# A recommendation tower on one core: the MLP's dense features as one banded pass, a reordered prologue, and rotated rows sent one item earlier

### What does this kernel compute?

```python
e = jnp.stack([tbl_0[ids[:, 0]], ..., tbl_38[ids[:, 38]]], axis=1)      # 2048 x 39 x 16
for idx, (W, b) in enumerate(params):                                   # three layers, 128 maps each
    z = jax.nn.relu(jnp.einsum('bhd,bkd,hks->bsd', x0, xk, W) + b[None, :, None])
    if idx != n_layers - 1:
        half = z.shape[1] // 2
        xk = z[:, :half, :]
        direct.append(z[:, half:, :])
    else:
        direct.append(z)
logit = jnp.sum(jnp.concatenate(direct, axis=1), axis=-1)               # 2048 x 256
h = jnp.concatenate([logit, dense_ctx], axis=1)                         # + 16 dense features
h = jnp.maximum(h @ W_top1 + b_top1, 0.0)                               # 272 -> 512
h = jnp.maximum(h @ W_top2 + b_top2, 0.0)                               # 512 -> 256
y = h @ W_top3                                                          # 256 -> 1
```

### What does the change do?

`BANDS` puts the dense features, and their weights, at partitions 0, 32 and 64 of one zero-filled operand of 80 partitions. One matmul over it adds three products: high by high, low features by high weights, and high features by low weights. The operand lies in the buffer `hi`, whose slots for the MLP are moved; its loads start a chunk earlier, and ScalarE and VectorE round and subtract it before the MLP. In the prologue the spread of the first tile goes by quarters as their gathers land, the subtraction for `w_lo` waits for the last gather, and the first rotated rows come in three groups where they came in two. In every later chunk the rotated rows are sent at item 2 of ScalarE's list, where they were sent at item 3.

```diff
-ROT_PLACE = 3
+ROT_PLACE = 2
+BANDS = (0, 32, 64)
+BANDED = 80
...
-        dense_sb = once[0:DENSE, 0:B]
-        wt1_sb = once[:, B:B + 2 * H1].rearrange("p (k m) -> p k m", k=2)
+        dense_in = x0rot[0:BANDED, 2:6, :].rearrange("p a n -> p (a n)")
+        wt1d_in = x0rot[0:BANDED, 6, :]
+        dense_st = hi[0:BANDED, 0:2, :, :].rearrange("p a b n -> p (a b n)")
+        wt1d_st = hi[0:BANDED, 2, 0, :]
+        wt1_sb = once[:, 0:2 * H1].rearrange("p (k m) -> p k m", k=2)
-        wt1d_sb = x0rot[0:DENSE, 2, 0:H1]
...
-        logit_hi, logit_lo = hi[:, 0, :, :], lo[:, 0, :, :]
-        hidden_hi, hidden_lo = (x[:, 2:4, :, :].rearrange("p a b n -> p (a b) n") for x in (hi, lo))
+        logit_hi, logit_lo = hi[:, 3, :, :], lo[:, 0, :, :]
+        hidden_hi = hi[:, 4:6, :, :].rearrange("p a b n -> p (a b) n")
+        hidden_lo = lo[:, 2:4, :, :].rearrange("p a b n -> p (a b) n")
...
-            groups = ((0, 2, s_rot_start), (2, T0 - 2, s_rot)) if start else ((0, T0, s_rot),)
+            groups = ((0, T0, s_rot),)
+            if start:
+                groups = ((0, 2, s_rot_start), (2, 2, s_rot_next), (4, T0 - 4, s_rot))
...
+            sp.wait_ge(s_prod, upto(end - 1, at(end - 1, 0, I0 - 1)))
+            sp.dma_start(dense_in, dense_t).then_inc(s_dense, 16)
+            sp.dma_start(wt1d_in, wt1d).then_inc(s_dense, 16)
+            sp.dma_start(wt2_sb, wt2.rearrange("(k p) m -> p k m", p=P)).then_inc(s_mlp_w, 16)
             sp.wait_ge(s_prod, upto(end, at(end, 2, I1 - 1)))
-            sp.dma_start(dense_sb, dense_t).then_inc(s_mlp_w, 16)
-            sp.dma_start(wt1_sb, wt1[0:2 * P, :].rearrange("(k p) m -> p k m", p=P)).then_inc(s_mlp_w, 16)
-            sp.dma_start(wt1d_sb, wt1[2 * P:, :]).then_inc(s_mlp_w, 16)
-            sp.dma_start(wt2_sb, wt2.rearrange("(k p) m -> p k m", p=P)).then_inc(s_mlp_w, 16)
+            sp.dma_start(wt1_sb, wt1.rearrange("(k p) m -> p k m", p=P)).then_inc(s_mlp_w, 16)
...
             dve.wait_ge(s_whi, 1)
+            dve.wait_ge(s_gather[3], 16 * len(QUARTERS[3]))
             nc.vector.tensor_tensor(w_lo[:, :, :, :], stage, w_hi[:, :, :, :].bitcast(F32),
                                     ALU.subtract).then_inc(s_wlo, 1)
...
+            dve.wait_ge(s_dense_hi, 2)
+            low, last = slice(BANDS[1], BANDS[1] + DENSE), slice(BANDS[2], BANDS[2] + DENSE)
+            subtract(dense_st[low, :], dense_in[low, :], dense_st[low, :], s_dense_lo)
+            subtract(wt1d_st[last, :], wt1d_in[last, :], wt1d_st[last, :], s_dense_lo)
...
+            def spread_first():
+
+                for n, fields in enumerate(QUARTERS):
+                    first, end = fields[0], fields[-1] + 1
+                    act.wait_ge(s_gather[n], 16 * len(fields))
+                    for i in range(ROT):
+                        last = nc.scalar.activation(
+                            emb_rot[:, :, F * i + first:F * i + end].rearrange("p d f -> p f d"),
+                            emb[:, first:end, :], ACT.Copy)
+                        if n == len(QUARTERS) - 1:
+                            last.then_inc(s_spread, 1)
...
-            spread(0)
+            spread_first()
...
-            act.wait_ge(s_mlp_w, 16 * 4)
+            act.wait_ge(s_dense, 32)
+            act.wait_ge(s_used, upto(end, max(k for k, item in enumerate(items_of(end)) if item[2] != WHOLE
+                                              and split_slot(Q - 1, end, k, HIS) < 3)))
+            nc.scalar.activation(dense_st, dense_in, ACT.Copy).then_inc(s_dense_hi, 1)
+            nc.scalar.activation(wt1d_st, wt1d_in, ACT.Copy).then_inc(s_dense_hi, 1)
+            act.wait_ge(s_mlp_w, 16 * 2)
...
-            pe.wait_ge(s_mlp_w, 16 * 4)
+            pe.wait_ge(s_mlp_w, 16 * 2)
             pe.wait_ge(s_reload, 16)
+            pe.wait_ge(s_dense_lo, 2)
...
-                    nc.tensor.matmul(ps_h1[m], wt1d_sb[:, ms], dense_sb[:, cols], start=False, stop=True) \
+                    nc.tensor.matmul(ps_h1[m], wt1d_st[:, ms], dense_st[:, cols], start=False, stop=True) \
                         .then_inc(s_h1, 1)
...
+    dense_t, wt1d = np.zeros((BANDED, B), f32), np.zeros((BANDED, H1), f32)
+    for band in BANDS:
+        dense_t[band:band + DENSE], wt1d[band:band + DENSE] = x["dense_ctx"].T, wt1[2 * S:]
```

More of the change, by code:

```diff
@@ L165, in back, with dlrm_tower @@
         c, k = c - 1, len(items_of(c - 1))
-def dlrm_tower(nc, tables, ids, dense_t, ident, w0a, w0b, w1_whole, w2_whole, w_split, cin_bias, wt1, bt1,
+def dlrm_tower(nc, tables, ids, dense_t, ident, w0a, w0b, w1_whole, w2_whole, w_split, cin_bias, wt1, wt1d, bt1,
                wt2, bt2, wt3, x0rows, logits, out):
@@ L240, in dlrm_tower @@
         s_mlp_w = sem("s_mlp_w")
+        s_dense = sem("s_dense")
+        s_dense_hi = sem("s_dense_hi")
+        s_dense_lo = sem("s_dense_lo")
         s_spill = sem("s_spill")
@@ L244, in dlrm_tower @@
         s_rot_start = sem("s_rot_start")
+        s_rot_next = sem("s_rot_next")
         s_rot = sem("s_rot")
@@ L553, in rotate @@
                     dve.wait_ge(s_rot_start, 16 * ROT)
-                if j == (1 if start else 0):
+                if start and j == 1:
+                    dve.wait_ge(s_rot_next, 16 * ROT)
+                if j == (2 if start else 0):
                     dve.wait_ge(s_rot, 16 * ROT * (n + 1))
@@ L952 @@
     wt1 = x["W_top1"][np.r_[swap, S:S + S + DENSE]]
+    dense_t, wt1d = np.zeros((BANDED, B), f32), np.zeros((BANDED, H1), f32)
+    for band in BANDS:
+        dense_t[band:band + DENSE], wt1d[band:band + DENSE] = x["dense_ctx"].T, wt1[2 * S:]
     arrays = {
         "ids": np.concatenate([x["ids"].reshape(BT, P, F), np.zeros((1, P, F), x["ids"].dtype)]),
-        "dense_t": np.ascontiguousarray(x["dense_ctx"].T),
+        "dense_t": dense_t,
         "ident": np.eye(P, dtype=f32),
@@ L962 @@
         "cin_bias": np.ascontiguousarray(cin_bias),
-        "wt1": np.ascontiguousarray(wt1),
+        "wt1": np.ascontiguousarray(wt1[:2 * S]),
+        "wt1d": wt1d,
         "bt1": np.ascontiguousarray(x["b_top1"].reshape(M1, P).T),
```

### Where does the old version spend its time?

The page is one execution under the profiler, slowest core; times in us unless marked ns, Lnnn a source line. Parts: engine busy times, 40 slices in busy tenths (PEclk is TensorE's granted clock), DMA queues, the critical chain, the costliest instruction groups (busy, mean ns, idle before and its releaser), DMA issues. The chain is left out here.

```text
span 2553.2 us, 35583 instructions
## 1 busy us (share of the span) xinstructions
PE 2411.3 (94%) x8424; PEld 1554.9 (61%) x8424; DVE 2189.9 (86%) x1943; ACT 1405.1 (55%) x1571; POOL 2136.5 (84%) x1332
## 2 busy tenths in 40 slices
PE   0699999999999999999999999999999999999999
PEld 0366666666666666666666666666666666666655
DVE  0499898989999898898999998998989998899971
ACT  1265555655556565555556555565655555565554
POOL 6589988989989898898898998888998998876660
PEclk9899999999999999999999999999999999999999
DMA  2887778777877877788787778778777877877730
GB/s 64 178 204 201 189 190 199 199 181 198 196 201 187 195 199 186 185 198 189 189 201 195 189 190 191 198 187 198 198 188 188 198 203 169 192 200 197 183 107 0
DMA packets 164274, 466.08 MB, mean 183 GB/s; under 512 B 55160, under 2 KB 69624, under 8 KB 156541
## 3 DMA queue, kind: packets, MB, share of 16 engines
q1 hardware_dynamic: 129574, 348.37, 51.3%
q10 hardware_dynamic: 14632, 111.63, 20.1%
q0 software_dynamic: 19968, 5.15, 2.4%
HBM read 455.13 MB, written 9.84 MB: 182 GB/s over the span
## 5 line engine op out<-in xcount | busy, mean ns | idle before, releaser
L320 POOL TENSOR_TENSOR lo<-prod,hi 128x1024 fp32r<-128x1024 f32 x576 | 1380.2, 2398 | 208.7 <-ACT hi L677 158.1
L577 DVE TENSOR_TENSOR prod<-x0rep,maps 128x1024 f32<-128x1024 f32 x896 | 1062.3, 1211 | 44.7 <-DMA x0rep<-x0rows 41.5
L780 PE MATMUL ps_z<-prod,w_sb 128*128 128x512 f32 (+1 forms) x2176 | 1012.6, 595 | 14.2 <-DVE prod L557 14.2
L677 ACT ACTIVATE hi<-prod 128x1024 fp32r<-128x1024 f32 x576 | 609.8, 1059 | 533.0 <-DVE prod L577 511.5
L819 PE MATMUL ps_z<-hi,w_lo 128*128 128x512 f32 x1920 | 816.3, 425 | 5.5 <-ACT hi L677 4.1
L792 PE MATMUL ps_z<-lo,w_hi 128*128 128x512 f32 x1920 | 723.4, 463 | 54.7 <-POOL lo L320 47.6
L819 PE MATMUL ps_z<-hi,w_hi 128*128 128x512 f32 x1920 | 757.7, 395 | 0.0
L448 POOL DMA_INDIRECT emb<-tbl,ids_sb x624 | 599.6, 961 | 126.0 <-issue 95.3
L780 PEld LDWEIGHTS ps_z<-prod,w_sb 128*128 128x128 f32 (+1 forms) x2176 | 413.0, 190 | 367.1 <-issue 311.6
L677 ACT ACTIVATE hi<-ps_v 128x1024 fp32r<-128x1024 f32 x384 | 393.8, 1025 | 310.3 <-DVE ps_v L577 291.3
L792 PEld LDWEIGHTS ps_z<-lo,w_hi 128*128 128x128 f32 x1920 | 355.2, 189 | 291.9 <-issue 135.5
(11 more groups left out here) (54 smaller groups left out, 399.4 us busy)
## 6 DMA issues: line engine op xcount, KB each, us to landing
x0rep<-x0rows SPq DMA_DIRECT2D x640, 256.0 KB, 3.3
x0rep<-x0rows SPq DMA_DIRECT2D x1280, 128.0 KB, 3.4
x0rot<-x0rows ACTq DMA_DIRECT2D x186, 546.0 KB
emb<-tbl,ids_sb POOLq DMA_INDIRECT x624
x0rows<-x0stack ACTq DMA_DIRECT2D x62, 78.0 KB
x0rows<-x0stack ACTq DMA_DIRECT2D x62, 42.0 KB
x0rep<-w_split SPq DMA_DIRECT2D x1, 1920.0 KB, 8.1
logits<-logit SPq DMA_DIRECT2D x15, 128.0 KB
```

The costliest lines, as they stand in the source:

```text
L320: op(lo[:, split_slot(q, c, k, LOS), :, :], product_of(q, c, k), hi[:, split_slot(q, c, k, HIS), :, :].bitcast(F32), ALU.subtract).then_in ...
L577: nc.vector.tensor_tensor(out, pair(parity, j), twice(maps), ALU.mult) \
L677: nc.scalar.activation(hi[:, split_slot(q, c, k, HIS), :, :], product_of(q, c, k), ACT.Copy).then_inc(s_hi, 1)
L780: last = nc.tensor.matmul(z[:, :], w[0:rows, tile, :], x[0:rows, i, :], start=first and i == 0, stop=final and i == len(tiles) - 1)
```

### How long did it take before?

| what | us |
|---|---|
| time, median of 3 runs (lowest to highest) | 2554.57 (2538.64 to 2554.89) |
| the profiled execution's own time | 2555.22 |
| its span | 2553.2 |
| TensorE busy | 2411.3 (94%) |
| VectorE busy | 2189.9 (86%) |
| GpSimd busy | 2136.5 (84%) |
| ScalarE busy | 1405.1 (55%) |
| first matmul of the prologue's transposes starts | 60.5 |
| first matmul of the MLP starts | 2476.2 |
| mean of a ScalarE rounding copy of 128x1024 from SBUF | 1.06 |
| mean of a VectorE subtraction of 128x1024 from PSUM | 1.22 |

### What happened to the run time?

Slower: a run takes 5.4% more time than it did.

The changed kernel took 2686.32 us, median of 6 runs (2680.99 to 2696.36), against 2552.57 us for the kernel before (6 runs, 2538.64 to 2563.9): a ratio of 1.0539, 95% interval 1.0512 to 1.0566. It is slower by 134 us.

A forecast was written before the change was run, and what follows sets the result against it. The prediction took TensorE's chain, 36.0 us a chunk, to bound the loop. Prologue 5, loop 14 and MLP 10 us summed to 29 us saved, for 2525 us, range 2497 to 2545.

The forecast's parts named there:

- 14 us won: Loop: sending rotated rows one item earlier wins a fifth of at most 70 us, as GpSimd and the replicas stand close behind.
- a ceiling of 70 us: Loop: at most 1.2 us a chunk can be won, from about 37.2 us down to the 36.0 us of TensorE's chain.
- its strongest rival: Loop: earlier rotated rows delay replicas, VectorE waits 0.8 us more a chunk, 50 us, for 2590 us; slower by over 1%: 0.05.
- 147.2 us as 2.3 us a chunk: Loop: VectorE's whole wait for rotated rows, taken as lost in the loop's chunks.
- the 5 us counted: Prologue: about 3.9 us from the delayed subtraction, 2.6 us from the early spread, less about 1.5 us before the rows' store.
- the split of the first rotated rows: Prologue: counted as winning nothing, since the replicated rows behind them arrive no sooner.
- 13 us from the banded pass: MLP: sixteen dense products, each about 0.23 us banded instead of 1.05 us for two fp32 instructions, save 13 us.
- 3 us of new work in front: MLP: new copies and subtractions before the first block hold TensorE up by about 3 us, so 10 us remain.

### Why was the prediction wrong?

**The main cause.** At item 2 the rotated rows, 1.68 MB in each chunk, are issued beside the last replicated rows of the chunk, which VectorE wants first, and ahead of the last gather of a tile, and delay both. With this one number changed in the kernel before, the time rose to 1.0673 of before; with it set back in the changed kernel, the time fell from 1.0539 to 0.994. Moving 2/7 of the bytes at the same item took 2526.22 us in one run, so it is the bytes, and issuing all of them behind the last replica, and in the chunk that spreads behind the last gather too, took 0.994 of before, so it is the order. The page "DMA: Bandwidth & Descriptors" of the Trainium skill states in the section "Issuing engines are not separate DMA queues" that transfers issued by different engines run on the same 16 DMA engines and interleave. The trace agrees: rows issued by ScalarE delayed rows issued by SyncE so that VectorE waited up to 9.9 us for them, and gathers issued by GpSimd so that ScalarE waited up to 6.5 us.

**The loop.** The prediction counted 14 us won, a fifth of a ceiling of 70 us, and this is the step that failed: the loop lost 159.4 us. The mechanism of the loss stood in the prediction as its strongest rival, rotated rows that push the replicas back, but with 0.8 us more wait a chunk and a chance of 0.05 for a kernel slower by over 1%. VectorE's wait for replicas grew by 281.8 us, 4.5 us for each of about 62 chunks, of which the rotated rows' shorter wait gave part back; 56 of the waits were of 2 us or more, where none was before. The gathers, for which ScalarE waited 71.4 us in the loop where it was 6.4, stood in no step of the prediction. The size and the order could be read in the kernel before: VectorE already waited 1.21 us for the last replica in one chunk (1217.98 us), and its rotated rows were issued only 2.9 us after the last replica. In one chunk of each kernel, the change moved their issue from 6.0 us after the chunk's first product (1244.66 to 1250.62) to 2.6 us after it (1248.81 to 1251.38), 3.4 us earlier, which is more than the 2.9 us that kept them apart. The price was then near the transfer's own length, about 6 us (an estimate, 1.68 MB at the 275 GB/s that the DMA engines moved there), and not a small addition: in that chunk VectorE waited 5.75 us for the last replica.

**The ceiling of the gain.** The prediction took 147.2 us as 2.3 us a chunk. Of these, 46.98 and 7.13 us lie ahead of the first two products of the prologue, where VectorE had nothing else to do; the loop held about 93 us, 1.5 us a chunk. Even when 2/7 of the bytes were moved and VectorE waited for no rotated rows in the loop, the kernel took 2526.22 us in one run, 12 us under the 2538.04 us of the rest of the change with item 3. As far as these runs show, there was little to win from the start.

**The prologue.** The prediction counted 5 us, and it was 8.3 us to the first layer-1 product. The prologue of the kernel after (timeline):

```profile
53.19 1.13 ACT L676 ACTIVATE emb_rot<-emb 128x160 f32<-128x160 f32 x3 [11.45 <-DMA emb<-tbl,ids_sb]
53.26 4.16 DVE L615 TENSOR_TENSOR w_lo<-x0rep,w_hi 128x3840 fp32r<-128x3840 f32 x1 [37.19 <-DMA emb<-tbl,ids_sb]
54.58 3.66 POOL L460 DMA_INDIRECT emb<-tbl,ids_sb  x1 [2.74 <-ACT emb_rot L676]
...
64.66 1.23 DVE L571 TENSOR_TENSOR prod<-ps_x,x0rot 117x1024 f32<-117x1024 f32 x1 [7.23 <-DMA x0rot<-x0rows]
...
80.49 1.23 DVE L591 TENSOR_TENSOR ps_v<-x0rep,maps 128x1024 f32<-128x1024 f32 x1 [7.52 <-DMA x0rep<-x0rows]
```

The spread behind the last gather took 1.13 us where it took 3.73, and started 3.5 us earlier; the first product of rotated rows started at 64.66 instead of 70.08 us, 5.4 us earlier, and these are the 5 us counted. For the split of the first rotated rows the prediction counted nothing, since the replicas behind them would arrive no sooner. This step missed, to the good: in the kernel before, layer 1 did not wait for replicas but for the maps of layer 0, which stood behind the second group of rotated rows (timeline):

```profile
78.44 2.95 DVE L557 TENSOR_TENSOR prod<-ps_x,x0rot 117x1024 f32<-117x1024 f32 x3 [7.13 <-DMA x0rot<-x0rows]
...
88.76 1.23 DVE L577 TENSOR_TENSOR ps_v<-x0rep,maps 128x1024 f32<-128x1024 f32 x1 [7.38 <-ACT maps L660]
```

With three groups these maps were done at 76.63 us instead of 88.73, and VectorE then waited 7.52 us for the replicas, which now set the start of layer 1. An estimate: with layer 0 only 5.4 us earlier, layer 1 would have started at 83.3 us, so the split gave the other 2.9 us; the split alone was not tried. The stretched gather moved with the subtraction: 3.66 us at 54.58 beside `w_lo`, 4.89 us before. The page "Advanced Engine Details and Errata" of the Trainium skill says under "GPSIMD Details" that GpSimd shares a read and a write interface with VectorE, which conflicts when a VectorE instruction has two inputs in SBUF. The trace agrees: this subtraction reads two, and in both kernels the gather beside it ended 0.8 us after the subtraction (23.91 and 23.10 us before, 58.24 and 57.42 us after) and not 0.94 us after its own start.

**The MLP.** The prediction counted 13 us from the banded pass less 3 us of new work in front, 10 us; from the last four GpSimd subtractions to the end it was 9.8 us. The kernel after (timeline and, in the second fence, the chain that ended last):

```profile
2624.03 1.92 ACT L759 ACTIVATE hi<-x0rot 80x2048 fp32r<-80x2048 f32 x1 [2.08 <-PE ps_z L828]
...
2626.49 3.95 DVE L634 TENSOR_TENSOR hi<-x0rot,hi 16x2048 fp32r<-16x2048 f32 x2 [4.45 <-ACT hi L760]
...
2630.81 3.75 PE L922 MATMUL ps_v<-x0rep 128*128 128x512 f32 x4 [3.62 <-DVE hi L634]
```

```profile
2647.46 1.88 PE ps_z L945 x4
...
2661.71 1.88 PE ps_z L945 x4
```

The blocks follow each other by 14.25 us, where it was 18.30 us (2494.00 to 2512.30), 4.05 us for each of three blocks, 12.2 us. The first block, from the same passes to its output, took 28.77 us where it took 26.43, 2.3 us more: TensorE waited 3.62 us for the new subtractions, and its first four matmuls then took 3.75 us, twice the 1.88 us that they take in the third group of outputs. In that stretch, 2630.8 to 2634.6 us, the granted clock was 0.50, the lower of the two levels, 1.2 GHz; from 2637.6 us on it was 1.00. The sum was right and its parts were each larger, so its match is in part luck: a dense product saved about 1.0 us (4.05 over 4) where 0.82 was counted, with the banded pass at 0.24 us in the chain as told. If all sixteen saved as much, 16.2 us, the price in front was 6.4 us where 3 was counted, an estimate, and it held a clock that the prediction had not counted.

### What carries over to other kernels?

Before a load is sent earlier, list the transfers that it will then run beside or overtake, and ask which of them is wanted first; if it passes one that is just in time, expect a price up to about the length of the moved transfer in every round: here 4.5 us a chunk, beside an estimated 6. A wait for one transfer bounds what an earlier issue can win, but only when the waits of the prologue are taken out of it. Keeping the order (behind the urgent load, on its queue or later in time) removed the loss here, and won nothing more.

### What did the runs show that was not expected?

The median landing time hid the whole loss: replicas took 3.3 and 3.4 us from issue to landing in the median before and 3.2 and 3.3 us after, while the wait for them rose from 44.1 to 325.9 us. In the chunk read, only the replicas issued last were late, one of them landing after 11.8 us, and a median does not see so few. With 2/7 of the rotated bytes the medians were 5.6 and 6.3 us, and the kernel was faster.

The small gathers suffered much from one large transfer: in the changed kernel the rotated rows were issued 1.7 us ahead of a tile's last gather, and its spread followed the gather by 9.7 us instead of 6.5 us; with the rotated rows issued behind the last replica on SyncE's queue it was 1.1 us ahead and 10.8 us.
